# A factorization tower on one core: a hint on the loops' back edges, and pair chunks formed from two and three loaded arrays

## The edit

Two things are changed. Each engine's loop is now made with `hint_back_edge=True`, which makes a branch-prefetch hint for the loop's closing branch the first instruction of every iteration. And the six chunks are formed from two arrays `one` (starting at fields 1 and 0) and three arrays `other` (shifts in steps of six), so that chunk c multiplies `one` c % 2 with `other` c // 2. The 11 extra rows, the rest runs and the order of the weights follow from that; 34 products stay in the rest. The high and low parts of the dense layers' operands, kept in the same buffers at the end, move with the buffers' sizes.

```diff
+ONES, OTHERS = 2, 3
+CHUNKS = ONES * OTHERS
...
+EXTRA_OTHERS = 2
...
+REST_RUNS = [(EXTRA + 1, (EXTRA + 1 + K18) % FIELDS, FIELDS - K18 - EXTRA - 1),
+             (FIELDS - K18 + EXTRA, EXTRA, K18 - EXTRA + 1),
+             (EXTRA, EXTRA + K19, FIELDS - K19 - EXTRA + 1),
+             (FIELDS - K18 + EXTRA, EXTRA + 1, K18 - EXTRA)]
...
+def one_first(i):
+    return ONES - 1 - i
+
+
+def other_first(j, shift):
+    return 1 + CHUNKS * shift + ONES * j
+
+
 def chunk_runs(c):
 
-    runs = [(i, CHUNK_SHIFTS, 0, CHUNK_SHIFTS * c + i, FIELDS) for i in range(CHUNK_SHIFTS)]
-    if c < len(EXTRA_PARTNERS):
-        runs.append((SHIFTED, 1, 0, EXTRA_PARTNERS[c], EXTRA))
+    i, j = c % ONES, c // ONES
+    runs = [(u, CHUNK_SHIFTS, one_first(i), other_first(j, u), FIELDS) for u in range(CHUNK_SHIFTS)]
+    if j < EXTRA_OTHERS:
+        runs.append((SHIFTED, 1, one_first(i), other_first(j, CHUNK_SHIFTS), EXTRA))
     return runs
...
-        one = sb("one", [P, 2, QCOLS], f32r)[:].bitcast(f32)
-        other = sb("other", [P, 2, CHUNKS, QCOLS], f32r)[:].bitcast(f32)
+        one = sb("one", [P, 2, ONES, QCOLS], f32r)[:].bitcast(f32)
+        other = sb("other", [P, 2, OTHERS, QCOLS], f32r)[:].bitcast(f32)
+        dense3 = sb("dense3", [3 * DENSE, BATCH], f32r)
...
-                sp.dma_start(one[0:SHIFTED, p, :], from_dram(p, 0, [QCOLS, FIELDS], [0, CHUNK_SHIFTS])).then_inc(one_spread[p], 16)
-                sp.dma_start(one[SHIFTED:P, p, :], from_dram(p, 0, [QCOLS, EXTRA])).then_inc(one_spread[p], 16)
-
-                sp.dma_start(other[SHIFTED:P, p, 0:len(EXTRA_PARTNERS), :],
-                             from_dram(p, EXTRA_PARTNERS[0], [QCOLS, EXTRA], [QCOLS, len(EXTRA_PARTNERS)])
-                             ).then_inc(one_spread[p], 16)
-                for c in range(CHUNKS):
-                    sp.dma_start(other[0:SHIFTED, p, c, :],
-                                 from_dram(p, CHUNK_SHIFTS * c, [QCOLS, FIELDS], [QCOLS, CHUNK_SHIFTS])
-                                 ).then_inc(other_spread[p][c], 16)
+                def spread_one(i):
+                    sp.dma_start(one[0:SHIFTED, p, i, :],
+                                 from_dram(p, one_first(i), [QCOLS, FIELDS], [0, CHUNK_SHIFTS])
+                                 ).then_inc(one_spread[p][i], 16)
+                    sp.dma_start(one[SHIFTED:P, p, i, :],
+                                 from_dram(p, one_first(i), [QCOLS, EXTRA])).then_inc(one_spread[p][i], 16)
+
+                def spread_other(j):
+                    sp.dma_start(other[0:SHIFTED, p, j, :],
+                                 from_dram(p, other_first(j, 0), [QCOLS, FIELDS], [CHUNKS * QCOLS, CHUNK_SHIFTS])
+                                 ).then_inc(other_spread[p][j], 16)
+
+                spread_one(0)
+                sp.dma_start(other[SHIFTED:P, p, 0:EXTRA_OTHERS, :],
+                             from_dram(p, other_first(0, CHUNK_SHIFTS), [QCOLS, EXTRA], [ONES * QCOLS, EXTRA_OTHERS])
+                             ).then_inc(extra_spread[p], 16)
+                spread_other(0)
+                spread_one(1)
+                spread_other(1)
+                spread_other(2)
...
-            with sp.Fori(0, TILES - 1) as t:
+            with nc.Fori(0, TILES - 1, engines=[sp.engine], hint_back_edge=True) as t:
                 tile(t)
...
-            with act.Fori(1, TILES - 1) as t:
+            with nc.Fori(1, TILES - 1, engines=[act.engine], hint_back_edge=True) as t:
                 tile(t)
...
-                dve.wait_ge(one_spread[q % 2], turns * (3 * 16))
-                dve.wait_ge(other_spread[q % 2][c], turns * 16)
+                i, j = c % ONES, c // ONES
+                dve.wait_ge(one_spread[q % 2][i], turns * (2 * 16))
+                dve.wait_ge(other_spread[q % 2][j], turns * 16)
+                dve.wait_ge(extra_spread[q % 2], turns * 16)
...
-                nc.vector.tensor_tensor(out=pairs[0:k, c, :], in0=one[0:k, q % 2, :], in1=other[0:k, q % 2, c, :],
+                nc.vector.tensor_tensor(out=pairs[0:k, c, :], in0=one[0:k, q % 2, i, :], in1=other[0:k, q % 2, j, :],
```

More of the change, by code:

```diff
@@ L28 @@
 SHIFTS = FIELDS // 2 + 1
+ONES, OTHERS = 2, 3
+CHUNKS = ONES * OTHERS
 CHUNK_SHIFTS = 3
-CHUNKS = SHIFTS // CHUNK_SHIFTS
 SHIFTED = CHUNK_SHIFTS * FIELDS
 EXTRA = P - SHIFTED
+EXTRA_OTHERS = 2
 K18, K19 = SHIFTS - 2, SHIFTS - 1
[L34 to L39, removed]
+REST_RUNS = [(EXTRA + 1, (EXTRA + 1 + K18) % FIELDS, FIELDS - K18 - EXTRA - 1),
+             (FIELDS - K18 + EXTRA, EXTRA, K18 - EXTRA + 1),
+             (EXTRA, EXTRA + K19, FIELDS - K19 - EXTRA + 1),
+             (FIELDS - K18 + EXTRA, EXTRA + 1, K18 - EXTRA)]
 REST = sum(n for _, _, n in REST_RUNS)
@@ L206, in dlrm_tower @@
         p1_low = top_parts[:, before_last:2 * before_last]
-        dense_parts = top_parts[0:3 * DENSE, 2 * before_last:2 * before_last + BATCH]
+        dense_parts = dense3[:]
         wt1_dense_parts = rest[0:3 * DENSE, :]
         wt1_whole = wt1_sb[:].rearrange("p c n -> p (c n)")
-        wt1_high = one.rearrange("p a n -> p (a n)").bitcast(f32r)
-        wt1_low = top_parts[:, 2 * before_last + BATCH:2 * before_last + BATCH + 2 * H1]
+        one_parts = one.rearrange("p a i n -> p (a i n)").bitcast(f32r)
+        wt1_high = one_parts[:, 0:2 * H1]
+        wt1_low = one_parts[:, 2 * H1:4 * H1]
         wt2_whole = wt2_sb[:].rearrange("p c n -> p (c n)")
@@ L252, in dlrm_tower @@
         fields_out = [sem(f"fields_out_{p}") for p in range(2)]
-        one_spread = [sem(f"one_spread_{p}") for p in range(2)]
-        other_spread = [[sem(f"other_spread_{p}_{c}") for c in range(CHUNKS)] for p in range(2)]
+        one_spread = [[sem(f"one_spread_{p}_{i}") for i in range(ONES)] for p in range(2)]
+        other_spread = [[sem(f"other_spread_{p}_{j}") for j in range(OTHERS)] for p in range(2)]
+        extra_spread = [sem(f"extra_spread_{p}") for p in range(2)]
         rest_spread = [sem(f"rest_spread_{p}") for p in range(2)]
@@ L454, in _ @@
             tile(0, first=True)
-            with pool.Fori(1, TILES - 1) as t:
+            with nc.Fori(1, TILES - 1, engines=[pool.engine], hint_back_edge=True) as t:
                 tile(t)
@@ L842, in _ @@
             tile(0, first=True)
-            with dve.Fori(1, TILES - 1) as t:
+            with nc.Fori(1, TILES - 1, engines=[dve.engine], hint_back_edge=True) as t:
                 tile(t)
@@ L932, in _ @@
             tile(0, first=True)
-            with pe.Fori(1, TILES - 1) as t:
+            with nc.Fori(1, TILES - 1, engines=[pe.engine], hint_back_edge=True) as t:
                 tile(t)
@@ L1053 @@
         for i in range(n):
-            f, g = m + i, (partner + i) % FIELDS
+            f, g = (m + i) % FIELDS, (partner + i) % FIELDS
             a[row + step * i] = W1[:, f, g]
```

## The computation

```python
def _cin_layer(x0, xk, W, b):
    out = jnp.einsum('bhd,bmd,shm->bsd', xk, x0, W) + b[None, :, None]
    return jax.nn.relu(out)
x1 = _cin_layer(x0, x0, W1, b1)      # W1: 128 x 39 x 39
x2 = _cin_layer(x0, x1, W2, b2)      # W2: 128 x 128 x 39
z = jnp.concatenate([x1.sum(axis=-1), x2.sum(axis=-1)], axis=-1)
h = jnp.concatenate([z, dense_ctx], axis=1)
h = jnp.maximum(h @ W_top1 + b_top1, 0.0)
h = jnp.maximum(h @ W_top2 + b_top2, 0.0)
y = h @ W_top3
```

## Baseline

| what | before |
| --- | --- |
| time, median of 3 | 2389.13 us |
| the profiled execution's own time | 2392.41 us |
| its span | 2390.5 us |
| TensorE busy, matmuls | 2217.6 us (93%) |
| VectorE busy | 2062.8 us (86%) |
| ScalarE busy | 1838.1 us (77%) |
| GpSimd busy | 1004.1 us (42%) |
| DMA moved | 355.13 MB, mean 149 GB/s |
| of it by the hardware queue q1 | 146.32 MB, 20.3% of 16 engines' span |
| issues of `other` on the sync queue | 384 of 234 KB, 64 of 88 KB |
| issues of `one` on the sync queue | 64 of 234 KB |

### One profiled run, no edit

How to read it: one execution, slowest core, us unless ns; L and a number is a source line. 1 busy time by engine, 2 the same in 40 slices (tenths; PEclk the granted TensorE clock), 3 DMA queues, 4 the chain that set the end, 5 groups by cost and what they waited for, 6 DMA issues and landing times.

```text
span 2390.5 us, 44163 instructions
## 1 busy us (share of the span) xinstructions
PE 2217.6 (93%) x9008; PEld 1648.6 (69%) x9008; DVE 2062.8 (86%) x5494; ACT 1838.1 (77%) x6479; POOL 1004.1 (42%) x929
## 2 busy tenths in 40 slices
PE   0689999999999999999999999999999999999999
PEld 0367777777777676777777777776767777677766
DVE  1379999989989898998999899898989989999992
ACT  0368888878878787887888788788878888888884
POOL 7524444444444444344444444444444444444110
PEclk9999999999999999999999999999999999999999
DMA  3467776776777677677777767776776777677650
GB/s 87 106 144 164 165 155 153 167 162 144 162 159 159 145 165 158 142 162 163 153 153 165 164 143 163 157 163 143 164 168 145 160 160 164 141 165 161 138 108 1
DMA packets 141699, 355.13 MB, mean 149 GB/s; under 512 B 30041, under 2 KB 41217, under 8 KB 140593
## 3 DMA queue, kind: packets, MB, share of 16 engines
q0 software_dynamic: 57664, 206.71, 46.8%
q1 hardware_dynamic: 83738, 146.32, 20.3%
q10 hardware_dynamic: 72, 0.14, 0.0%
HBM read 124.88 MB, written 8.66 MB: 56 GB/s over the span
## 4 chain that ended last, share of the span: by engine, by line
PE 71%; DVE 13%; issue 8%; ACT 2%; POOL 2%; SPq 1%; DMA 1%; DVEq 1%; ACTq 0%
PE parts L920 19%; PE parts L922 18%; PE parts L921 18%; PE x_sum L884 12%; DVE lanes L805 5%; DVE p_part L681 2%; POOL rows L402 2%; ACT scaled L555 1%; DVE relu_sum L714 1%; DVE pairs L650 1%; PE turned L869 1%; DVE folded L706 1%; DMA other<-spread_from 1%; PE parts L951 1%; PE x_sum L878 1%
## 5 line engine op out<-in xcount | busy, mean ns | idle before, releaser
L920 PE MATMUL parts<-w_high,x_high 128*128 128x512 f32 (+1 forms) x2560 | 1165.5, 455 | 89.3 <-DVE lanes L805 55.8
L555 ACT ACTIVATE lanes<-parts,act_fields 128x128 f32<-128x128 f32 x3072 | 879.6, 402 | 263.0 <-PE parts L922 259.7
L805 DVE SCALAR_TENSOR_TENSOR lanes<-parts,dve_fields,lanes 128x128 f32<-128x128 f32 x3328 | 948.6, 341 | 131.3 <-PE parts L922 123.5
L921 PE MATMUL parts<-w_low,x_high 128*128 128x512 f32 (+1 forms) x2560 | 992.6, 388 | 0.0
L922 PE MATMUL parts<-w_high,x_low 128*128 128x512 f32 (+1 forms) x2560 | 992.1, 388 | 0.0
L555 ACT ACTIVATE scaled<-parts,act_fields 128x128 f32<-128x128 f32 x3072 | 845.4, 417 | 116.3 <-PE parts L922 116.3
L402 POOL DMA_INDIRECT rows<-tbl,idx x650 | 751.1, 1155 | 200.7 <-issue 199.4
L430 POOL DMA_DIRECT2D lanes<-scaled x256 | 248.1, 969 | 1106.9 <-ACT scaled L555 1080.0
L920 PEld LDWEIGHTS parts<-w_high,x_high 128*128 128x128 f32 x2560 | 482.5, 188 | 327.9 <-DVE lanes L805 113.6
L921 PEld LDWEIGHTS parts<-w_low,x_high 128*128 128x128 f32 x2560 | 483.9, 189 | 168.5 <-issue 91.4
L922 PEld LDWEIGHTS parts<-w_high,x_low 128*128 128x128 f32 x2560 | 482.0, 188 | 97.0
(11 more groups left out here) (99 smaller groups left out, 747.5 us busy)
## 6 DMA issues: line engine op xcount, KB each, us to landing
lanes<-scaled POOLq DMA_DIRECT2D x256, 768.0 KB, 7.3
other<-spread_from SPq DMA_DIRECT2D x384, 234.0 KB
one<-spread_from SPq DMA_DIRECT2D x64, 234.0 KB
rows<-tbl,idx POOLq DMA_INDIRECT x650
spread_from<-fields_t SPq DMA_DIRECT2D x64, 132.0 KB
other<-spread_from SPq DMA_DIRECT2D x64, 88.0 KB
rest<-rest SPq DMA_DIRECT2D x63, 68.0 KB
rest<-rest_low SPq DMA_DIRECT2D x63, 68.0 KB
```

The source lines that it names most:

```text
L555: last_one = nc.scalar.activation(into, parts[:, g % BANKS, S2 * j:S2 * (j + 1)], ACT.Copy, scale=act_fields[:, m, i:i + 1])
L805: nc.vector.scalar_tensor_tensor(out=into, in0=part, scalar=scale, in1=into if made else b2_rows[:], op0=ALU.mult, op1=ALU.add).then_inc(t ...
L920: nc.tensor.matmul(into, high, w2_high[:, w], start=True, stop=False)
L921: nc.tensor.matmul(into, high, w2_low[:, w], start=False, stop=False)
```

## Forecast, written ahead of the run

The prediction took TensorE, 93% busy, to set the loop's pace. From 2389 us it took 20 for waits, 6 for clock and 3 for start-up loads, giving 2360 us, range 2344 to 2378 with a chance of 8 in 10.

## Timing with the edit

New time over old: 0.9882, so faster.

The changed kernel takes 2360.2 us, the median of four executions (2358.42 to 2362.52); the kernel before, beside it, 2389.07 us (2386.12 to 2390.07). The ratio is 0.9882, with a 95% interval of 0.9865 to 0.9899: 28.9 us, or 1.2%, less.

The account below looks back on a forecast made before the run.

Parts of the forecast that it names:

- TensorE sets the pace and the jump reaches it only in part: In the loop TensorE is 93% busy; its five banks let only part of ScalarE's 3.6 us per edge reach it.
- 20 us of waits won back: At the 13 edges, the hint returns about 20 us of TensorE's waiting for ScalarE's first product of a tile.
- ScalarE's jump is what TensorE waits for: At looped tiles' ends, ScalarE's jump, 46.9 us idle in 13, makes TensorE wait 20.0 us for its first product.
- TensorE's own jump costs nothing: At the edges, if the hint removes most of the jump, TensorE's own jump is hidden like ScalarE's remaining 0.72 us copy.
- The term for the clock: At a guessed third of the 13 edges, granted clock loses 13% of 10 us; up to 6 us come back.
- The loads: At the start-up, two large loads fewer in each of the first quarters should give about 3 us.
- fewer bytes give nothing in the loop: In the loop, loads are made quarters ahead and pairs hardly wait for them, so moving fewer bytes gains nothing.

## Afterwards

### Why the prediction came out at the right time, and which of its steps did not

The main cause: the jump back to the top of its loop left ScalarE idle for 3.6 us and VectorE for 2.1 us in each of 13 iterations, and both jumps ended just ahead of results that TensorE needs early in the next tile. With hints on these two loops alone, and the new loads, the kernel took 2359.6 us; with the new loads and no hint 2380.3; with the new loads and the hint on ScalarE alone 2384.6, with hints on all but ScalarE 2389.1. VectorE's hint alone was not run.

The forecast was 2360 us and 2360.2 were measured. That it fits to 0.2 us is luck: one step was incomplete, two terms had other sizes or reasons than stated, and two effects were in no term. The steps one by one; "the loop" is the stretch from VectorE's first sum of p1 to its last, one such sum in each of the 16 tiles, and an edge is the jump from one looped tile to the next.

- That TensorE sets the pace and the jump reaches it only in part was right. Forecast were 20 us of waits won back; TensorE's idle time in the loop fell by 17.8 us, from 75.7 to 57.9.
- That ScalarE's jump is what TensorE waits for was incomplete. The forecast took 20 us of waits for ScalarE as ScalarE's alone and gave VectorE's 27.0 us of idle time no part in the sum. With ScalarE's hint alone, 20.6 us of waits at the edges appeared on VectorE's pairs in their place. A wait is put down to whoever ends it last; the second to last was hidden close behind. The forecast held only because the change hints both.
- That TensorE's own jump costs nothing was right: without its hint nothing was lost (2359.6 for 2360.2 us). Whether that jump is hidden or takes no time, the runs do not tell.
- The term for the clock came near by luck. Forecast were 6 us, from a guess that a third of 13 edges lose 13% of 10 us. In the profile of the kernel before the clock fell behind two edges, to 0.57 over 4 us at each: about 3.4 us in all. TensorE's busy time in the loop fell by 7.8 us with the same 8204 matmuls. A second part of that is the restart: at all 13 edges the first matmul after the wait takes 0.50 us and not 0.23, about 3.5 us (an estimate). About 0.9 us stay unexplained.
- Left out was a cost of the hint. In the last tile, 22 us after its start, ScalarE stands idle once for 3.46 us, and TensorE waits 1.9 us for it. It is in every kernel with ScalarE's hint and in none without. In the profile with all hints and the old loads, TensorE's clock fell behind that wait as well (0.57 over 4 us, about 1.7 us).
- The loads: 3 us were forecast at the start and 3.8 us came in the changed kernel's profile. In the four other profiles with the new loads it was 2.3 to 3.7 us. But the old loads with the hints came 1.2 us earlier there too, so the size is sure only to about a microsecond. That fewer bytes give nothing in the loop missed: with the loads alone it was 4.2 us shorter. Of that, 1.9 us are TensorE's waits at the edges, the longest of which was 1.6 us and not 1.9; the clock fell behind none of them. Whether the shorter waits kept the clock up is not shown. With the hints in place 1.7 us is left of it (2052.5 to 2050.8 us), so in the whole change this hardly shows: the loads add 3.0 us to the 26.0 us of the hints.
- The last 81 us of the profiled execution, 4.1 us shorter than before, were in no term. The same 296 matmuls ran there at a granted clock of 1.00 and not 0.94. All five profiles with the new loads show 80.5 to 81.0 us, both with the old loads 85.1 and 85.5. But the executions of one kernel differ as much (2382.4 to 2395.9 us for the kernel before), and the three others of all hints with the old loads lay 4 to 7 us under the profiled one. Whether the moved buffers or chance set the clock there stays open.

Once per iteration the idle stretches of 2.1 and 3.6 us came with nothing waited for, and with the hints they went. The instruction queue points to the loading of code. In each of ScalarE's 13 idle stretches in the kernel before it moved two packets, and the same two where all loops but ScalarE's have the hint; the DMA view of one of them (940.5 to 944.3 us; packets, MB, share):

```profile
q14 instruction: 2, 0.02, 1.0%
```

Over the whole run, with the new loads, it moved 211 packets with no hint, 199 with ScalarE's hint alone or with all but ScalarE's, 187 with ScalarE's and VectorE's, and 186 with all five. The Trainium skill describes such a jump ("Runtime: NRT & Kernel Launch", section "Instruction fetch mechanics"): a taken branch whose target lies outside the engine's small instruction window has to fetch that code by DMA before it goes on. The trace agrees in that code was loaded in every one of the 13 stretches.

### What to carry to other kernels

Look for idle time marked as "issue" that comes back once per iteration on the same instruction: it is worth what the pacing engine waits for it and not its own length. Here the hints gave 1.6 us per iteration with the new loads and 2.0 with the old (20.1 and 26.0 us over 13 iterations), where ScalarE's jump took 3.5 to 3.6 us. Before crediting one engine, ask which other engine has a stretch of the same sort that ends nearly as late, and take both away together: with the new loads, ScalarE's hint alone gave nothing, nor did the hints on all loops but ScalarE's, and ScalarE's and VectorE's together gave 0.9%. Take the first and last occurrence of an instruction that runs once per tile as marks; they split a difference into start, loop and end, and show which part a change can have made. Let a window that is to show a fall of the clock reach until the clock is back: windows of 10 us that ended too early showed 1.6 us of a loss of 3.4 us here.

### What the runs showed of the hardware

A loop hint is not free at the exit. With ScalarE's hint, an idle stretch of 3.4 to 3.5 us appeared once in the last tile in four kernels, none at any of the 13 back edges; without it the reverse. Here it cost TensorE 1.9 us; a loop of two or three iterations might gain nothing. This was not tried.

A jump's length is not fixed: ScalarE's unhinted jump took 3.61 us on average before (3.0 to 4.0 at single edges), 3.47 us with fewer loads, and 3.84 us with fewer loads and all other engines hinted. What sets it was not isolated.

TensorE's clock did not fall at every edge. In the kernel before it fell to 0.50 behind two of 13, after waits of 1.81 and 1.90 us, and not behind one after a wait of 1.85 us; with hints on all loops but ScalarE's it fell behind three, with the new loads and no hint behind none.
